# Vision tower on one core: the second pair of token tiles embedded in three rounded terms, V's weight differences made in halves

## The chip, the cores and the metric

One core of a Trainium2 chip runs the whole program. The metric is the device time in microseconds (us) of one execution; the kernel before took 295.16 us, the median of 3 runs (294.85 to 295.22).

## The reference, cut to what matters

64 images of 3x64x64 are cut into 16 patches each: 1024 tokens of 768 features. They are embedded into 256 features (a matmul with the token weights W, plus bias and position), and go through an attention layer (16 heads of 64, causal within an image), a feed-forward layer with rounded operands, a second attention layer and an int8 product.

```python
p = x.reshape(B, C, NP, PS, NP, PS).transpose(0, 1, 2, 4, 3, 5)
p = p.transpose(0, 2, 3, 1, 4, 5)
p = p.reshape(B, NP * NP, IN_FEAT)
out = jnp.einsum('bnf,of->bno', p, W) + b + pos_emb
...
h = _L0_tok_ref(x, L0_tok_W, L0_tok_b, L0_tok_pos_emb)
h = h + _L0_attn_ref(_layernorm(h, axis=-1), L0_attn_Q_w, L0_attn_Q_b, L0_attn_K_w, L0_attn_K_b, L0_attn_V_w, L0_attn_V_b, L0_attn_O_w, L0_attn_O_b)
```

Only the embedding and the start of the first attention layer are touched by the change.

## The kernel before

The 1024 tokens are 8 tiles of 128, in two halves of 4 tiles. The embedding works on pairs of tiles, s = 0 to 3. Each pair goes into one of two slots of the accumulator memory (`dslot`), which VectorE empties into `h` while it adds the bias. Each attention pass p works on one half: layer 0 is p = 0 and 1.

**Two ways to multiply.** A plain fp32 matmul (`embed_full`, L785) stands in the trace as two MATMUL records. The other way splits both operands into an upper part, rounded by ScalarE to fp32r ("hi"), and a lower part, the difference made by VectorE ("lo"), and takes three terms of one record each: hi times hi, hi times lo, lo times hi (`embed`, L798, and `split_product`, L591). Before the change the pairs s = 0 and 1 are embedded by `embed_full` and s = 2 and 3 by `embed`. For the latter ScalarE rounds the token weights in three chunks (`round_tok`, L1204) and the patches of a pair in three chunks (`round_patches`, L1209); VectorE makes the differences (`split_tok`, L1437, `split_patches`, L1442).

**Loads.** The SP queue issues all loads in the order of the list `loads` (L328): six chunks `first` (token weights and pair 0), three chunks `patches1_0` to `patches1_2` (pair 1), `tok_bias`, `pos`, pairs 2 and 3, then the weights of the first attention layer. GpSimd adds `pos` to `tok_bias` (L401), and the first emptying of a slot by VectorE waits for that.

**Weights of the first layer.** `wqkv0` lies in six pieces of 1024 columns: pieces 0, 1 and 2 are Q, K and V for the first 128 features, 3, 4 and 5 the same for the second 128. They are worked on in the order 2, 5, 0, 3, 1, 4 (L60), so V's two pieces come first. ScalarE rounds a piece (`split_hi`, L990), VectorE makes its difference (`split_lo`, L1409) and raises the semaphore `lo_ready`. TensorE projects V in 8 parts (`project_v`, L621): part n uses tile n % 4 and columns 0 to 511 of V's weights for n < 4 and columns 512 to 1023 for the rest.

**Order on each engine.** It is written out by hand, and every engine works in order.
- TensorE: warm-up, embedding of s = 0 to 3, where the transposes of the first half's normalised tiles (`turn("first", 1)`) come between the two parts of s = 3, V parts 0, 1 and 2, Q and K of head pairs 0 and 1, V part 3, the scores of unit 0 (L649), Q and K of pairs 2 and 3, V part 4, and so on. Its outputs other than `dslot` go round a ring of four banks that ScalarE empties.
- VectorE (from L1483): differences of the token weights, `embed(0, 0)`, statistics, differences of pairs 2 and 3 with `embed(0, 1)`, statistics and `normalise(0, 0)` between them, V's two pieces, the lower part of the transposed x (`split_x`, L1459) for four tiles, the other four pieces, `embed(1, 0)` and `embed(1, 1)`, statistics of the second half (`statistics(1)`, which ends in `veps`, L1310), `split_w1` (L1465), then the softmax of unit 0 (L1538), which needs the scores.
- GpSimd: the sum of `tok_bias` and `pos`; the power (L407) for the first half; the power for the second half as soon as `veps` of the second half is there; then four additions of the output bias to `h` (`add_bias`, L496), which wait for nothing later than that.

Of the kernel before, what the change touches and what calls it, by code (L numbers as in the profile page):

```python
# [22 lines left out]
ALU = mybir.AluOpType  # L23
ACT = mybir.ActivationFunctionType
AX = mybir.AxisListType
F32 = mybir.dt.float32
# [6 lines left out]
P = 128  # L33
IMAGES, PATCHES, D, HEADS, DH = 64, 16, 256, 16, 64
TOKENS = IMAGES * PATCHES
TILES = TOKENS // P
HALVES = 2
HT = TILES // HALVES
# [3 lines left out]
KF = FEAT // P  # L42
PAIRS = HEADS // 2
QUADS = HEADS // 4
HDIM = HEADS * DH
# [9 lines left out]
HI, LO = 0, 1  # L55
# [3 lines left out]
PIECE = KD * 3 * HDIM // PIECES  # L59
INIT_ORDER = [[2, 5, 0, 3, 1, 4], [0, 1, 3, 4, 2, 5]]  # L60
# [65 lines left out]
def build(nc, t):  # L126

    with ExitStack() as ctx:
# [6 lines left out]
        def sem(name):  # L135
            return ctx.enter_context(nc.semaphore(name))
# [138 lines left out]
        wo_lo_ready = sem("wo_lo_ready")  # L275
        hi_ready = sem("hi_ready")
        lo_ready = sem("lo_ready")
        w1_hi = sem("w1_hi")
        w1_lo = sem("w1_lo")
        h_biased = sem("h_biased")  # L280
# [264 lines left out]
        def _(pe):  # L545
# [11 lines left out]
            def d_use(key):  # L557

                n = D_AT[key]
                assert n == issued[1], key  # L560
                issued[1] += 1
                if n >= D_RING:
                    pe.wait_ge(slot_emptied[n % D_RING], n // D_RING)
                return dslot[n % D_RING], slot_full[n % D_RING]
# [56 lines left out]
            def project_v(p, n):  # L621

                c, i = n // HT, n % HT
                late, ready = None, None
                if p == 0 and n < HT:
                    pe.wait_ge(hi_ready, 2)
                    pe.wait_ge(xt_lo, n + 1)
                    if n == 0:
                        late, ready = 2, lambda: pe.wait_ge(lo_ready, 2)
                elif n == 0:  # L630
                    pe.wait_ge(lo_ready, (p // HALVES + 1) * PIECES)
                col = 2 * HDIM + c * (HDIM // 2)
                split_product(a_use((p, "v", n))[:, :], lambda a, k: xt[:, a, k, i * P:(i + 1) * P],
                              lambda b, k: wqkv[:, b, k, col:col + HDIM // 2], late, ready).then_inc(act_full, 1)
# [147 lines left out]
                                       start=(k == 0), stop=(k == KD - 1))  # L782
                mm.then_inc(act_full, 1)

            def embed_full(s):  # L785

                slot, full = d_use(("embed", s))
                for k in range(KF):
                    if s == 0:
                        pe.wait_ge(loaded[f"first{k}"], 16)  # L790
                    elif k % 2 == 0:
                        pe.wait_ge(loaded[f"patches1_{k // 2}"], 16)
                    for i in range(2):
                        x = first[:, k, D + i * P:D + (i + 1) * P] if s == 0 else patches[:, 0, k, i * P:(i + 1) * P]
                        mm = pe.matmul(slot[:, i, 0:D], x, tok_w[:, k, :], start=(k == 0), stop=(k == KF - 1))  # L795
                mm.then_inc(full, 1)

            def embed(s):  # L798

                slot, full = d_use(("embed", s))  # L800
                for part in ("hi", "lo"):
                    if part == "lo" and s == HALVES * D_OUT - 1:
                        pe.wait_ge(consts, 1)
                        turn("first", 1)
                    for g in range(KF // 2):
                        if part == "hi":
                            pe.wait_ge(tok_lo_ready, g + 1)
                            pe.wait_ge(patch_hi_ready, 3 * (s - 2) + g + 1)
                        else:
                            pe.wait_ge(patch_lo_ready, 3 * (s - 2) + g + 1)  # L810
                        for e in range(2):
                            i = 2 * s + e
                            for k in range(2):
                                if part == "hi":
                                    x = patch_hi[s][g][:, k, e * P:(e + 1) * P]
                                    pe.matmul(slot[:, e, 0:D], x, tok_hi[g][:, k, :], start=(g + k == 0), stop=False)  # L816
                                    pe.matmul(slot[:, e, 0:D], x, tok_lo[g][:, k, :], start=False, stop=False)  # L817
                                else:
                                    mm = pe.matmul(slot[:, e, 0:D], patch_lo[:, s - 1, 2 * g + k, e * P:(e + 1) * P],  # L819
                                                   tok_hi[g][:, k, :], start=False, stop=(2 * g + k == KF - 1))  # L820
                mm.then_inc(full, 1)
# [97 lines left out]
                    int8_transpose(0, i)  # L919

            warm_up()
            embed_full(0)
            embed_full(1)
            for s in range(2, HALVES * D_OUT):
                embed(s)
            def next_qk(p):
                project_qk(p, 0)
# [30 lines left out]
        def _(act):  # L958
# [248 lines left out]
                act.activation(tok_hi[g], tok_w[:, 2 * g:2 * g + 2, :], ACT.Copy).then_inc(tok_hi_ready, 1)  # L1207

            def round_patches(s, g):  # L1209
                if g == 0:  # L1210
                    act.wait_ge(loaded[f"patches{s}"], 16)
                act.activation(patch_hi[s][g], patches[:, s - 1, 2 * g:2 * g + 2, :], ACT.Copy)\
                    .then_inc(patch_hi_ready, 1)
# [2 lines left out]
            act.activation(first_use[:, :], ones[:, 0:1], ACT.Copy)  # L1216
            for g in range(KF // 2):
                round_tok(g)
            for s in range(2, HALVES * D_OUT):
                for g in range(KF // 2):  # L1220
                    round_patches(s, g)
            pieces = INIT_ORDER[0]
# [52 lines left out]
        def _(dve):  # L1275
# [133 lines left out]
            def split_lo(layer, piece):  # L1409

                cols = slice(piece * PIECE, (piece + 1) * PIECE)
                hi, lo = (wqkv[:, part, :, :].rearrange("p k n -> p (k n)")[:, cols] for part in (HI, LO))
                dve.wait_ge(hi_ready, layer * PIECES + INIT_ORDER[layer].index(piece) + 1)
                dve.tensor_tensor(lo, raw[layer][:, cols], hi.bitcast(F32), ALU.subtract).then_inc(lo_ready, 1)

            def quantise_rhs():

                dve.wait_ge(loaded["rT"], 16)
                step(dve.tensor_reduce(rmax[:, :], rT[:, :, :], AX.X, ALU.max, apply_absolute_value=True))
                settle()  # L1420
                step(dve.tensor_scalar(rscale[:, :], rmax[:, :], 1e-12, 1.0 / INT8_MAX, ALU.max, ALU.mult))
                settle()
                step(dve.reciprocal(rrec[:, :], rscale[:, :]))
                settle()
                for c in range(KD):
                    step(dve.tensor_scalar(rT[:, c, :], rT[:, c, :], rrec[:, c:c + 1], MAGIC, ALU.mult, ALU.add))
                settle()
                step(dve.tensor_scalar(rT[:, :, :], rT[:, :, :], MAGIC + INT8_MAX, MAGIC - INT8_MAX,
                                       ALU.min, ALU.max))
                settle()  # L1430
                dve.tensor_scalar(rqT[:, :, :], rT[:, :, :], MAGIC, None, ALU.subtract).then_inc(rq_ready, 1)
                dve.wait_ge(consts, 1)
                for c in range(KD):
                    last = dve.tensor_scalar(rdiag[:, c, :], ident[:, :], rscale[:, c:c + 1], None, ALU.mult)
                last.then_inc(rq_ready, 1)

            def split_tok(g):  # L1437
                dve.wait_ge(tok_hi_ready, g + 1)
                dve.tensor_tensor(tok_lo[g], tok_w[:, 2 * g:2 * g + 2, :], tok_hi[g].bitcast(F32),
                                  ALU.subtract).then_inc(tok_lo_ready, 1)  # L1440

            def split_patches(s, *gs):  # L1442
                for g in gs:
                    ks = slice(2 * g, 2 * g + 2)
                    dve.wait_ge(patch_hi_ready, 3 * (s - 2) + g + 1)
                    dve.tensor_tensor(patch_lo[:, s - 1, ks, :], patches[:, s - 1, ks, :], patch_hi[s][g].bitcast(F32),
                                      ALU.subtract).then_inc(patch_lo_ready, 1)

# [10 lines left out]
            def split_x(i):  # L1459
                dve.wait_ge(act_emptied, A["x", "first", i] + 1)  # L1460
                cols = slice(i * P, (i + 1) * P)
                dve.tensor_tensor(xt[:, LO, :, cols], xt_full[:, :, cols], xt[:, HI, :, cols].bitcast(F32),
                                  ALU.subtract).then_inc(xt_lo, 1)
# [19 lines left out]
            pieces = INIT_ORDER[0]  # L1483
            for g in range(KF // 2):
                split_tok(g)
            dve.wait_ge(tokb_ready, 1)
            embed(0, 0)
            dve.wait_ge(slot_emptied[0], 1)
# [6 lines left out]
            statistics(0)  # L1495
            normalise(0, 0)
            split_patches(3, 0, 1, 2)
            split_lo(0, pieces[0])
            split_lo(0, pieces[1])
            for i in range(HT):  # L1500
                split_x(i)
            split_lo(0, pieces[2])
            dve.wait_ge(slot_full[0], HALVES)
# [9 lines left out]
                dve.wait_ge(emptied, HALVES)  # L1513
            token_stats(1, 0, HT)
            statistics(1)
            dve.wait_ge(lo_ready, PIECES)
            split_w1()

# [242 lines left out]
```

## Time and profile before

| | |
|---|---|
| median of 3 runs | 295.16 us |
| the profiled execution: time | 293.89 us |
| the profiled execution: span from first to last instruction | 292.1 us |
| mean granted clock of TensorE | 0.997 |
| TensorE matmuls busy | 283.2 us (97% of the span) |
| VectorE busy | 220.8 us (76%) |
| ScalarE busy | 169.5 us (58%) |
| GpSimd busy | 99.4 us (34%) |
| bytes read from HBM | 15.66 MB |

The profiled execution took 1.8 us more than its span, and 1.27 us less than the median of the runs. A busy time that is near the span says which engine limits the kernel as a whole. What limits a stage has to be read from the waits of that stage.

### The profile page before, as it was taken

The page shows a single profiled execution, that of the slowest core. Times are in us where ns is not written, and L with a number is a line of the kernel's source. Part 1 is how long each engine was busy: PE and PEld are TensorE (multiplying, and loading weights), DVE is VectorE, ACT ScalarE, POOL GpSimd, SP SyncE. Part 2 cuts the span into 40 slices and gives each one's busy share as a digit, 9 for nine tenths or more (in the row PEclk, how much of TensorE's full clock was granted, in tenths as well). Part 3 has the DMA queues.
Part 4 walks back from the last instruction along what each step waited for, and adds up shares of the span by engine and source line. Part 5 has one row for each costly group of instructions (what it writes and reads, how often), then busy time and mean ns, then how long its engine had stood idle before and what let it go on. Part 6 is the DMA issues. An engine that isn't in the chain of part 4 may idle for free.

```text
span 292.1 us, 7967 instructions
## 1 busy us (share of the span) xinstructions
PE 283.2 (97%) x3417; PEld 241.2 (83%) x3420; DVE 220.8 (76%) x439; ACT 169.5 (58%) x303; POOL 99.4 (34%) x112
## 2 busy tenths in 40 slices
PE   8999999999999999999999999999999999999992
PEld 7897787879898788899888888787988888877991
DVE  1579889998669878960678589999863879987574
ACT  3378775864644366745568544675847355668332
POOL 4010340315335003635132311218634100576942
PEclk9999999999999999999999999999999999999998
DMA  6999200000000000400660000000000000000112
GB/s 227 404 408 409 90 2 2 3 2 2 0 4 0 2 3 0 147 2 2 203 266 1 0 2 1 2 2 2 2 2 2 0 2 0 3 2 2 39 38 72
DMA packets 6771, 17.22 MB, mean 59 GB/s; under 512 B 1360, under 2 KB 3024, under 8 KB 6224
## 3 DMA queue, kind: packets, MB, share of 16 engines
q1 hardware_dynamic: 6736, 16.71, 15.6%
q8 instruction: 27, 0.44, 0.6%
q14 instruction: 8, 0.07, 0.1%
HBM read 15.66 MB, written 1.05 MB: 57 GB/s over the span
## 4 chain that ended last, share of the span: by engine, by line
PE 86%; DVE 8%; ACT 3%; issue 1%; ACTq 0%; DVEq 0%; POOL 0%; POOLq 0%
PE banks L600 46%; PE dslot L716 6%; PE banks L671 5%; PE dslot L728 5%; PE dslot L717 5%; PE dslot L649 4%; PE dslot L795 4%; DVE kept L1538 3%; PE dslot L754 2%; DVE pt L1574 2%; PE banks L570 2%; PE banks L827 1%; PE dslot L819 1%; PE dslot L817 1%; PE dslot L816 1%
## 5 line engine op out<-in xcount | busy, mean ns | idle before, releaser
L600 PE MATMUL banks<-xt,wqkv 128*128 128x512 f32 x384 | 91.4, 394 | 0.0
L600 PEld LDWEIGHTS banks<-xt,wqkv 128*128 128x128 f32 x384 | 71.8, 188 | 16.1
L600 PE MATMUL banks<-wqkv,xt 128*128 128x512 f32 x192 | 50.7, 402 | 0.5 <-issue 0.5
L1574 DVE STREAM_TRANSPOSE pt<-work 32x512 f32<-32x512 f32 x64 | 45.0, 703 | 1.2
L600 PEld LDWEIGHTS banks<-wqkv,xt 128*128 128x128 f32 x192 | 34.9, 188 | 8.7 <-issue 0.6
L489 POOL TENSOR_TENSOR ot_lo<-early,ot_hi 128x512 fp32r<-128x512 f32 x16 | 20.8, 1323 | 60.3 <-ACT ot_hi L1030 60.3
L489 POOL TENSOR_TENSOR ot_lo<-ot_full,ot_hi 128x512 fp32r<-128x512 f32 x14 | 18.3, 1333 | 46.2 <-ACT ot_hi L1030 46.2
L1542 DVE TENSOR_TENSOR work<-dslot,alibi 32x512 f32<-32x512 f32 x32 | 22.0, 687 | 11.9 <-PE dslot L649 11.0
L717 PE MATMUL dslot<-wo_lo,ot_hi 128*128 128x256 f32 x128 | 30.6, 279 | 0.0
L1538 DVE COPY_PREDICATED kept<-keep,dslot 32x512 f32<-32x512 uint32 x32 | 23.7, 739 | 7.6 <-PE dslot L649 6.8
L407 POOL TENSOR_TENSOR rstd<-veps,mhalf 128x4 f32<-128x4 f32 x7 | 10.1, 1439 | 48.8 <-DVE veps L1310 48.8
L1013 ACT ACTIVATE work<-banks 128x512 f32<-128x512 f32 x24 | 14.3, 598 | 20.5 <-PE banks L600 18.7
L717 PEld LDWEIGHTS dslot<-wo_lo,ot_hi 128*128 128x128 f32 x128 | 24.1, 188 | 0.2
L600 PE MATMUL banks<-xt,w 128*128 128x512 f32 x96 | 23.0, 395 | 0.0
L600 PEld LDWEIGHTS banks<-xt,w 128*128 128x128 f32 x96 | 17.7, 188 | 3.8
L1030 ACT ACTIVATE ot_hi<-banks,bqkv 128x512 fp32r<-128x512 f32 x30 | 20.8, 695 | 0.0
L414 POOL TENSOR_TENSOR xt<-xt_full,xt 128x256 fp32r<-128x256 f32 x20 | 14.9, 782 | 10.4 <-ACT xt L975 10.4
L671 PEld LDWEIGHTS banks<-pt,work 64*64 64x64 f32 x768 | 13.6, 134 | 5.0 <-issue 4.3
L1052 ACT ACTIVATE work<-banks,b 128x512 fp8e4<-128x512 f32 x16 | 10.9, 688 | 11.1 <-PE banks L600 11.1
L671 PE MATMUL banks<-pt,work 64*64 64x64 f32 x768 | 16.4, 222 | 0.5 <-ACT early L983 0.5
L1017 ACT ACTIVATE work<-work 128x512 f32<-128x512 f32 x16 | 10.1, 629 | 11.7 <-DVE work L1553 11.6
L1004 ACT ACTIVATE early<-banks,bqkv 128x512 f32<-128x512 f32 x16 | 11.0, 688 | 9.8 <-PE banks L600 9.8
(176 smaller groups left out, 527.4 us busy)
## 6 DMA issues: line engine op xcount, KB each, us to landing
work<-wqkv_dram SPq DMA_DIRECT2D x6, 512.0 KB, 9.7
early<-wqkv_dram SPq DMA_DIRECT2D x6, 512.0 KB, 5.6
ot<-w_dram SPq DMA_DIRECT2D x2, 1024.0 KB, 16.3
early<-first_dram SPq DMA_DIRECT2D x6, 256.0 KB, 4.1
early<-patches_dram SPq DMA_DIRECT2D x2, 768.0 KB, 6.9
wo<-wo_dram SPq DMA_DIRECT2D x1, 1024.0 KB, 16.2
early<-wo_dram SPq DMA_DIRECT2D x1, 1024.0 KB, 9.9
early<-patches_dram SPq DMA_DIRECT2D x3, 256.0 KB, 5.2
```

The costliest lines, as they stand in the source:

```text
L414: pool.tensor_tensor(xt[:, LO, :, cols], xt_full[:, :, cols], xt[:, HI, :, cols].bitcast(F32), ALU.subtract).then_inc(xt_lo, 1)
L489: pool.tensor_tensor(ot_lo[layer][:, pair, :], ot_full[layer][:, pair, :], ot_hi[:, pair, :].bitcast(F32), ALU.subtract).then_inc(o_lo, 1)
L600: mm = pe.matmul(out, lhsT(a, k), rhs(b, k), start=((k, a, b) == terms[0]), stop=((k, a, b) == terms[-1]))
L671: mm = pe.matmul(out[c][e * DH:(e + 1) * DH, at:at + HP], v[pair // 4 * HT + i][rows, head * DH:(head + 1) * DH], pt[rows, unit % 2, (e * ...
L716: pe.matmul(out, ot_hi[:, k, cols], wo_hi[layer][k], start=False, stop=False)
L717: pe.matmul(out, ot_hi[:, k, cols], wo_lo[layer][:, k, :], start=False, stop=False)
L728: mm = pe.matmul(out_of(p, i), ot_lo[layer][:, k, i * P:(i + 1) * P], wo_hi[layer][k], start=False, stop=(k == PAIRS - 1 and (i % 2 == 1 o ...
L1013: act.activation(v[n], filled((p, "v", n))[:, :], ACT.Copy).then_inc(act_emptied, 1)
L1030: ins = act.activation(dst[:, pair + j, :].rearrange("p (i c k) -> p i c k", c=2, k=HP), src, ACT.Identity, bias=bqkv[layer][:, 2 * PAIRS ...
L1538: ins = dve.copy_predicated(kept[rows, q % 2, :, :], m.broadcast_to([WIN, UNIT, WIN]), src)
L1542: ins = dve.tensor_tensor(dst.rearrange("p (h i) k -> p h i k", i=HT), src.rearrange("p (h i) k -> p h i k", i=HT), m, ALU.add)
L1574: last = dve.transpose(pt[rows, q % 2, :, near], S[rows, q % 2, :, :])
```

## The change

Pair s = 1 is embedded in three terms like s = 2 and 3: 12 plain matmuls go and 36 rounded ones come, with three roundings on ScalarE and three differences on VectorE. V's two pieces are no longer split whole ahead of `split_x`: VectorE makes the difference of the columns of V parts 0 to 3 of the first piece, then `split_x(0)`, then the same of the second piece, then `split_x` of the other tiles. The other halves, for V parts 4 to 7, are made after the statistics of the second half, ahead of `split_w1`, and have a semaphore of their own, which TensorE waits for ahead of V part 4. The loads are the same.

```diff
@@ project_v
                 elif n == 0:
...
+                elif p == 0 and n == HT:
+                    pe.wait_ge(v_rest, 2)
@@ embed_full
-            def embed_full(s):
-
-                slot, full = d_use(("embed", s))
+            def embed_full():
+
+                slot, full = d_use(("embed", 0))
                 for k in range(KF):
-                    if s == 0:
-                        pe.wait_ge(loaded[f"first{k}"], 16)
-                    elif k % 2 == 0:
-                        pe.wait_ge(loaded[f"patches1_{k // 2}"], 16)
+                    pe.wait_ge(loaded[f"first{k}"], 16)
@@ embed (and split_patches alike)
-                            pe.wait_ge(patch_hi_ready, 3 * (s - 2) + g + 1)
+                            pe.wait_ge(patch_hi_ready, 3 * (s - 1) + g + 1)
@@ TensorE's order
             warm_up()
-            embed_full(0)
-            embed_full(1)
-            for s in range(2, HALVES * D_OUT):
+            embed_full()
+            for s in range(1, HALVES * D_OUT):
                 embed(s)
@@ round_patches
-                if g == 0:
+                if s == 1:
+                    act.wait_ge(loaded[f"patches1_{g}"], 16)
+                elif g == 0:
                     act.wait_ge(loaded[f"patches{s}"], 16)
@@ ScalarE's order
-            for s in range(2, HALVES * D_OUT):
+            for s in range(1, HALVES * D_OUT):
                 for g in range(KF // 2):
                     round_patches(s, g)
@@ new on VectorE
+            def split_v(c, piece):
+
+                at = piece * PIECE + c * (HDIM // 2)
+                cols = slice(at, at + HDIM // 2)
+                hi, lo = (wqkv[:, part, :, :].rearrange("p k n -> p (k n)")[:, cols] for part in (HI, LO))
+                dve.wait_ge(hi_ready, INIT_ORDER[0].index(piece) + 1)
+                return dve.tensor_tensor(lo, raw[0][:, cols], hi.bitcast(F32), ALU.subtract)
@@ VectorE's order
                 split_tok(g)
+            split_patches(1, 0, 1, 2)
             dve.wait_ge(tokb_ready, 1)
             embed(0, 0)
...
             split_patches(3, 0, 1, 2)
-            split_lo(0, pieces[0])
-            split_lo(0, pieces[1])
-            for i in range(HT):
+            split_v(0, pieces[0]).then_inc(lo_ready, 1)
+            split_x(0)
+            split_v(0, pieces[1]).then_inc(lo_ready, 1)
+            for i in range(1, HT):
                 split_x(i)
...
             statistics(1)
+            for piece in pieces[:2]:
+                split_v(1, piece).then_inc(v_rest, 1)
             dve.wait_ge(lo_ready, PIECES)
             split_w1()
```

## Rows read from the trace of the kernel before

**Rows 1.** The page's first part: busy time, share of the span, instructions.

```profile
PE 283.2 (97%) x3417; PEld 241.2 (83%) x3420; DVE 220.8 (76%) x439; ACT 169.5 (58%) x303; POOL 99.4 (34%) x112
```

**Rows 2.** The chain of waits, 0 to 70 us: start, length, what.

```profile
62.14 0.53 ACT work L1017
...
65.62 0.93 PE banks L570 x6
```

**Rows 3.** The timeline of TensorE, 0 to 40 us: start, length, what [idle before].

```profile
0.98 2.93 PE L827 MATMUL banks<-ones 128*128 128x128 f32 x12 [0.98 <-POOL ones L385]
3.70 10.89 PE L795 MATMUL dslot<-early 128*128 128x256 f32 x48
14.24 0.47 PE L816 MATMUL dslot<-w,wqkv 128*128 128x256 f32 x1
...
17.30 1.60 PE L819 MATMUL dslot<-w,patch_lo 128*128 128x256 f32 x12
...
24.55 4.44 PE L600 MATMUL banks<-wqkv,xt 128*128 128x512 f32 x18 [0.47 <-issue]
```

**Rows 4.** The timeline of ScalarE, 0 to 62 us.

```profile
7.99 0.63 ACT L1207 ACTIVATE w<-early 128x512 fp32r<-128x512 f32 x1 [0.98 <-DMA early<-first_dram]
12.51 1.67 ACT L1212 ACTIVATE wqkv<-early 128x512 fp32r<-128x512 f32 x3 [3.89 <-DMA early<-patches_dram]
```

**Rows 5.** The timeline of the SP queue, 0 to 14 us: DMA issues.

```profile
3.52 1.40 SPq L369 DMA_DIRECT2D early<-patches_dram  x3
```

**Rows 6.** The page's last part: DMA issues, KB each, median us to landing.

```profile
early<-patches_dram SPq DMA_DIRECT2D x3, 256.0 KB, 5.2
```

**Rows 7.** The timeline of VectorE, 0 to 70 us.

```profile
11.53 0.76 DVE L1453 TENSOR_TENSOR h<-dslot,tok_bias 128x256 f32<-128x256 f32 x2 [2.18 <-POOL tok_bias L401]
...
14.63 0.76 DVE L1453 TENSOR_TENSOR h<-dslot,tok_bias 128x256 f32<-128x256 f32 x2 [0.17 <-PE dslot L795]
...
19.95 1.89 DVE L1446 TENSOR_TENSOR patch_lo<-early,w 128x512 fp32r<-128x512 f32 x3
21.76 2.35 DVE L1414 TENSOR_TENSOR wqkv<-work,wqkv 128x1024 fp32r<-128x1024 f32 x2
24.03 1.42 DVE L1462 TENSOR_TENSOR xt<-xt_full,xt 128x256 fp32r<-128x256 f32 x4
...
33.45 0.17 DVE L1310 TENSOR_SCALAR veps<-moments 128x4 f32<-128x4 f32 x1
33.56 2.29 DVE L1467 TENSOR_TENSOR w<-ot,w 128x2048 fp32r<-128x2048 f32 x1
37.15 3.06 DVE L1538 COPY_PREDICATED kept<-keep,dslot 32x512 f32<-32x512 uint32 x4 [1.30 <-PE dslot L649]
```

**Rows 8.** The timeline of GpSimd, 0 to 62 us.

```profile
10.77 0.73 POOL L401 TENSOR_TENSOR tok_bias<-tok_bias,pos 128x256 f32<-128x256 f32 x1 [6.89 <-DMA pos<-pos_dram]
17.49 1.02 POOL L407 TENSOR_TENSOR rstd<-veps,mhalf 128x4 f32<-128x4 f32 x1 [6.00 <-DVE veps L1310]
33.70 3.02 POOL L407 TENSOR_TENSOR rstd<-veps,mhalf 128x4 f32<-128x4 f32 x1 [15.19 <-DVE veps L1310]
36.70 2.82 POOL L496 TENSOR_TENSOR h<-h,bo 128x256 f32<-128x256 f32 x4
```

**Rows 9.** The timeline of all engines around 201 us, in the second layer.

```profile
199.89 0.87 DVE L1553 TENSOR_TENSOR work<-work,rowmax 128x512 f32<-128x512 f32 x1
...
200.14 1.23 POOL L496 TENSOR_TENSOR h<-h,bo 128x256 f32<-128x256 f32 x1
...
200.69 1.76 DVE L1480 TENSOR_TENSOR wo_lo<-early,wo_hi 128x1024 fp32r<-128x1024 f32 x1
...
201.33 1.72 POOL L496 TENSOR_TENSOR h<-h,bo 128x256 f32<-128x256 f32 x1
```

**Rows 10.** The timeline of all engines at 91.8 us.

```profile
91.70 0.73 POOL L496 TENSOR_TENSOR h<-h,bo 128x256 f32<-128x256 f32 x1
91.76 1.22 DVE L1564 TENSOR_TENSOR work<-work,rinv 128x512 f32<-128x512 f32 x1
```

More of the change, by code:

```diff
@@ L277, in build @@
         lo_ready = sem("lo_ready")
+        v_rest = sem("v_rest")
         w1_hi = sem("w1_hi")
@@ L783, in int8_product @@
                 mm.then_inc(act_full, 1)
-            def embed_full(s):
-                slot, full = d_use(("embed", s))
+            def embed_full():
+                slot, full = d_use(("embed", 0))
                 for k in range(KF):
-                    if s == 0:
-                        pe.wait_ge(loaded[f"first{k}"], 16)
-                    elif k % 2 == 0:
-                        pe.wait_ge(loaded[f"patches1_{k // 2}"], 16)
+                    pe.wait_ge(loaded[f"first{k}"], 16)
                     for i in range(2):
-                        x = first[:, k, D + i * P:D + (i + 1) * P] if s == 0 else patches[:, 0, k, i * P:(i + 1) * P]
-                        mm = pe.matmul(slot[:, i, 0:D], x, tok_w[:, k, :], start=(k == 0), stop=(k == KF - 1))
+                        mm = pe.matmul(slot[:, i, 0:D], first[:, k, D + i * P:D + (i + 1) * P], tok_w[:, k, :],
+                                       start=(k == 0), stop=(k == KF - 1))
                 mm.then_inc(full, 1)
@@ L807, in embed @@
                             pe.wait_ge(tok_lo_ready, g + 1)
-                            pe.wait_ge(patch_hi_ready, 3 * (s - 2) + g + 1)
+                            pe.wait_ge(patch_hi_ready, 3 * (s - 1) + g + 1)
                         else:
-                            pe.wait_ge(patch_lo_ready, 3 * (s - 2) + g + 1)
+                            pe.wait_ge(patch_lo_ready, 3 * (s - 1) + g + 1)
                         for e in range(2):
@@ L1444, in split_patches @@
                     ks = slice(2 * g, 2 * g + 2)
-                    dve.wait_ge(patch_hi_ready, 3 * (s - 2) + g + 1)
+                    dve.wait_ge(patch_hi_ready, 3 * (s - 1) + g + 1)
                     dve.tensor_tensor(patch_lo[:, s - 1, ks, :], patches[:, s - 1, ks, :], patch_hi[s][g].bitcast(F32),
```

## The prediction, made blind

> **What bounds the kernel now.** I read the page first. TensorE is busy for 97% of the span [rows 1], so over the whole kernel an idle TensorE is what costs time. That says nothing about one stage, so the chain of waits comes next, from its end back to the first 70 us. After 65.62 us it runs through TensorE almost all the way. Ahead of that it doesn't: the transposes at 65.62 waited for ScalarE, whose line of work began at 62.14 with the exponential of softmax unit 2, and that one waited for VectorE [rows 2]. VectorE's timeline shows why. From 37.15 it works through one softmax unit after another, and only the first of them waited for TensorE, for 1.30 us [rows 7]. So there are two stretches. Up to 37.15 TensorE sets the time and VectorE is 1.3 us early. From 37.15 to 62.1 VectorE sets it. The later kernel hangs on the transposes at 65.62. Whatever moves the start of the first softmax moves the end by as much, and that start is the later of two things: the scores from TensorE and the end of VectorE's split_w1. Call it X; before, X = 37.15.
>
> **TensorE's side.** The plain matmuls of two pairs are 48 records from 3.70 to 14.24 [rows 3], 0.22 us each, so pair 1's 24 cost 5.2 us. A rounded one costs 0.12: 12 of them take 1.60 us, of which 0.28 is the last one's own length [rows 3]. 36 cost 4.3 us. That saves 0.9 us, if the operands are there. Pair 1's chunks are issued from 3.52 to 4.9 and land some 5.2 us later [rows 5, 6], so at 8.7, 9.2 and 9.7 (up to 10.0). ScalarE is free at 8.6 and idles until 12.51 [rows 4]; it rounds a chunk in 0.63. VectorE is idle too until 11.53 [rows 7] and makes three differences, the last from about 10.6 to 11.3. TensorE comes to pair 1 at about 9.2, uses a chunk's upper part for 1 us and comes to the lower parts at about 12. So the new work of ScalarE and VectorE lies in idle time, and I cost it at nothing for TensorE. If that cover were gone, each late chunk would cost TensorE its lateness. Pairs 2 and 3 move up with it: ScalarE has rounded pair 2 by 14.2 [rows 4], while TensorE uses the first chunk from 13.4 and the last from 15.4.
>
> The second gain is the idle 0.47 us ahead of V part 0 [rows 3]. That part waited for split_x(0), which stood behind both of V's pieces. With one half piece ahead of it split_x(0) ends at about 23.0, and TensorE comes at 23.3. V parts 1 and 2 find their lower parts ready 0.3 to 0.6 us early. The sum is 0.9 + 0.4 = 1.3 us: scores at 35.85.
>
> **VectorE's side.** Let T be the start of veps of the second half, 33.45 before [rows 7]. Three terms move it.
> 1. V's two pieces, 2.27 us (21.76 to 24.03), leave the place ahead of it, and two halves come, at 0.60 each (the three differences of the same size from 19.95 to 21.76) [rows 7]: 1.06 us earlier.
> 2. The new third difference of pair 1 (10.6 to 11.3) meets GpSimd's addition of tok_bias at 10.77 [rows 8], for which embed(0, 0) waits. The trace has what happens when the two engines meet with operations that read two operands from SBUF. The power at 33.70 took 3.02 us instead of 1.02, ending 0.87 after split_w1 [rows 7, 8]. The difference of VectorE at 91.76 took 1.22 us instead of 0.69 behind an addition that had begun 0.06 before [rows 10]. One waits until 0.15 us before the other's end. Either way embed(0, 0) is later by 0.3 to 0.6, I take 0.45. Of it 0.17 is absorbed, as embed(0, 1) waited that long [rows 7]: 0.28 later. The lower bound is nothing, should the chunk land early enough.
> 3. All the rest up to T is the same work without a wait of its own. T = 33.45 - 1.06 + 0.28 = 32.67.
>
> Behind T stood split_w1 alone, from T + 0.11 to T + 2.40. GpSimd's power, asked for at T + 0.25, waited behind it, and nobody needed it soon. Now three such operations of VectorE stand there, and GpSimd has a power and four additions for the same time, none of which waits for anything else. Who goes first when VectorE has the next instruction ready and GpSimd is waiting? One place shows it [rows 9]: the addition asked for at 200.14 waited behind VectorE's operation that ended at 200.76. VectorE's next was there at 200.69, and GpSimd still went first: the addition ended at 201.37, and the VectorE operation took 1.76 us, where one of its size takes about 1.2 (two in 2.35 [rows 7]). The next addition, at 201.33, then waited for it. They took turns. By turns:
> - first half: T + 0.11 to T + 0.80
> - power: T + 0.64 to T + 1.66
> - second half, ready at T + 0.71: T + 1.52 to T + 2.21
> - first addition: T + 2.08 to T + 2.81
> - split_w1, ready at T + 2.12: T + 2.67 to T + 4.96
>
> X = 32.67 + 4.96 = 37.63, which is 0.48 us later than before, although the scores are there at 35.85. **Gain of 1.3 us on TensorE, nothing of it at the end.** The copies of the first softmax unit read the scores from the accumulators and met additions of this kind before without growing (3.06 us for four, beside additions from 36.70 to 39.5 [rows 7, 8]), so the rest passes on unchanged.
>
> How long the power holds VectorE off is the one price that no row shows, since VectorE never started such an operation beside a running power. The bounds are 0 and its length of 1.02. I take the upper, because the additions, the nearest rows, hold for their whole length. The Trainium skill, page "SBUF — State Buffer", section "Who interferes with whom", says the same of any such pair: the one that issues first gets the shared ports for the whole instruction. By that rule the sum stays as it stands.
>
> **Sum.** The profiled execution of 293.89 us becomes 294.4. It lies 1.27 us below the median of the runs shown, 295.16, which becomes 295.6.
>
> **The rivals.**
> - *VectorE keeps its turn.* Its three operations follow each other closely and GpSimd waits for all. X = T + 0.11 + 0.60 + 0.60 + 2.29 = 36.27, 0.88 earlier: 294.3 us, or 293.9 without term 2, where TensorE's 1.3 is the limit. For it: the three are queued back to back. Against it: rows 9. The same comes out if the power holds for under 0.3 us, since its additions then come behind split_w1. Chance 0.28.
> - *Turns, but cheaper.* Term 2 is nothing, or the power holds for half its length: X between 37.1 and 37.35, so 295.1 to 295.4. Chance 0.20.
> - *Slower.* In my forecast TensorE stands still for 1.3 + 0.5 us more than before, most of it ahead of the transposes at 65.62. If the clock falls to its lower level there, the kernel is slower for good. At that level a record of 128 columns took 0.24 us in the warm-up (12 in 2.93), against 0.22 for 256 columns at the full one [rows 3]. A stretch as long as the warm-up's, 2.9 us, at half speed would cost 1.5 us more: 297.1. It decides if the idle time comes in one piece. Against it: TensorE's waits at the ring of banks on the way there split it. Chance 0.05.
> - *The change doesn't deliver on TensorE.* Late chunks eat the 0.9 us. That alone costs nothing at the end, as X is VectorE's by 1.8 us in my forecast, so it has no chance of its own.
>
> **How the numbers follow.** My forecast has 0.42, with a range of its own from 295.3 to 295.9; 0.05 is left for what I don't see. A measurement of this kernel can tell about 0.2% (0.6 us) from no change, so faster is below 294.57 and slower above 295.75. Faster: 0.28 and 0.02 of the rest. Slower: 0.4 of my own case (0.17), 0.05 for the clock, 0.03 of the rest. Same: 0.45. The range has to take in the first rival's main value, 294.3, and my own with its spread: 294.1 to 296.1.
>
> **What would show it.** Right: a power behind the second half's statistics of about 1.4 us, the second half of V's differences at about 1.5 us instead of 0.69, split_w1 at about 2.8 instead of 2.29, the first softmax starting behind split_w1 and no longer behind the scores, and V part 0 at about 23.3 with no idle time. Wrong: a power of over 3.5 us and both halves at 0.69 (then the first rival), an addition of tok_bias of 0.73 (term 2), idle time of TensorE between 9 and 14 us, or a granted clock below full near 64 us.

## The result: 0.57% faster, outside the stated range

| | before | changed |
|---|---|---|
| median of 5 runs each | 294.85 us (294.35 to 295.22) | 293.36 us (292.66 to 293.52) |
| ratio, 95% interval | | 0.9943 (0.993 to 0.9955) |
| profiled execution: time, span | 293.89, 292.1 | 293.11, 291.3 |
| start of the first softmax, X | 37.15 | 36.33 |
| start of veps of the second half, T | 33.45 | 32.84 |

I had forecast 295.6 us and got 293.36. The sign I had called likeliest, no change, is wrong: the change is clearly faster.

The timeline of VectorE in the changed kernel, to be laid beside [rows 7]:

```profile
9.79 2.02 DVE L1455 TENSOR_TENSOR patch_lo<-early,wqkv 128x512 fp32r<-128x512 f32 x3
12.43 0.76 DVE L1462 TENSOR_TENSOR h<-dslot,tok_bias 128x256 f32<-128x256 f32 x2 [0.63 <-POOL tok_bias L402]
...
15.09 0.75 DVE L1462 TENSOR_TENSOR h<-dslot,tok_bias 128x256 f32<-128x256 f32 x2
...
32.84 0.17 DVE L1311 TENSOR_SCALAR veps<-moments 128x4 f32<-128x4 f32 x1
32.92 1.29 DVE L1423 TENSOR_TENSOR wqkv<-work,wqkv 128x512 fp32r<-128x512 f32 x2
34.13 2.28 DVE L1476 TENSOR_TENSOR w<-ot,w 128x2048 fp32r<-128x2048 f32 x1
36.33 3.06 DVE L1551 COPY_PREDICATED kept<-keep,dslot 32x512 f32<-32x512 uint32 x4
```

The timeline of GpSimd, beside [rows 8]:

```profile
11.23 1.17 POOL L402 TENSOR_TENSOR tok_bias<-tok_bias,pos 128x256 f32<-128x256 f32 x1 [7.34 <-DMA pos<-pos_dram]
...
33.09 1.39 POOL L408 TENSOR_TENSOR rstd<-veps,mhalf 128x4 f32<-128x4 f32 x1 [14.12 <-DVE veps L1311]
34.45 4.65 POOL L497 TENSOR_TENSOR h<-h,bo 128x256 f32<-128x256 f32 x4
```

Lay the two beside each other. The power was asked for at 33.09 and took 1.39 us, where I had worked out 1.41: it was let in at the end of the first half, at about 33.46, and ended at 34.48. The second half ran from 33.52 to 34.2, in the middle of the power, and the pair took 1.29 us, as two of them do without GpSimd. split_w1 kept its 2.28 us, and only the additions waited for it. So the engines changed turns as forecast, and the power's turn cost VectorE nothing.

The timeline of TensorE, beside [rows 3]:

```profile
3.70 6.24 PE L794 MATMUL dslot<-early 128*128 128x256 f32 x24
9.89 0.36 PE L816 MATMUL dslot<-w,wqkv 128*128 128x256 f32 x1
...
14.28 0.28 PE L816 MATMUL dslot<-w,wqkv 128*128 128x256 f32 x1
...
22.27 1.68 PE L819 MATMUL dslot<-w,patch_lo 128*128 128x256 f32 x12
23.79 4.37 PE L601 MATMUL banks<-wqkv,xt 128*128 128x512 f32 x18
...
34.99 1.16 PE L652 MATMUL dslot<-work 64*64 64x64 f32 x64
...
64.83 0.93 PE L571 MATMUL banks<-ident,xn 128*128 128x128 f32 x6 [0.40 <-ACT ot_hi L1029]
```

Pair 1 takes 4.39 us (9.89 to 14.28), and V part 0 follows the embedding without idle time. The first softmax starts right behind split_w1 (34.13 + 2.28 = 36.41, less the 0.08 by which two such instructions overlap). The scores hardly held it up less: they end at 36.15, and before, where they decided, the first softmax began 0.17 us after their end (36.98 and 37.15). That would be 36.32. So the two limits on X meet within 0.01 us here. The transposes at 64.83 still wait for the line that starts at X. They are 28.50 us behind it, against 28.47 before.

The chain of waits ahead of X has changed engines. Before, it ran through TensorE:

```profile
3.91 10.69 PE dslot L795 x48
...
24.55 11.35 PE banks L600 x48
...
37.15 0.74 DVE kept L1538
```

In the changed kernel's profile it runs through VectorE and GpSimd, back to the landing of `pos`:

```profile
5.46 5.62 DMA pos<-pos_dram
11.23 1.18 POOL tok_bias L402
...
34.20 2.07 DVE w L1476
36.33 0.73 DVE kept L1551
```

There is a gap in these numbers. X moved by 0.82 us and the span by 0.8, but the medians by 1.49. The experiments had to explain both the free turn and this gap.

### The profile page after: what moved, and what is told of

It is laid out like the page before. It is cut to its first block, busy times and chain, and to the rows that moved or that the text cites. A ratio compares the mean times of both kernels' runs of the same rounds, so it can differ in the third digit from the quotient of the medians.

```text
span 291.3 us, 8006 instructions
## 1 busy us (share of the span) xinstructions
PE 282.7 (97%) x3432; PEld 241.4 (83%) x3432; DVE 222.7 (76%) x444; ACT 171.5 (59%) x306; POOL 100.0 (34%) x112
## 3 DMA queue, kind: packets, MB, share of 16 engines
HBM read 15.66 MB, written 1.05 MB: 57 GB/s over the span
## 4 chain that ended last, share of the span: by engine, by line
PE 74%; DVE 15%; ACT 3%; issue 3%; DMA 2%; SPq 1%; POOL 1%; DVEq 0%; ACTq 0%; POOLq 0%
PE banks L601 42%; PE dslot L719 5%; PE banks L674 5%; PE dslot L731 5%; PE dslot L720 5%; PE dslot L652 4%; DVE kept L1551 3%; PE dslot L757 2%; DMA pos<-pos_dram 2%; DVE pt L1587 2%; SPq L370 1%; PE banks L571 1%; DVE patch_lo L1455 1%; DVE wqkv L1415 1%; DVE xn L1322 1%
## 5 line engine op out<-in xcount | busy, mean ns | idle before, releaser
L408 POOL TENSOR_TENSOR rstd<-veps,mhalf 128x4 f32<-128x4 f32 x7 | 8.5, 1208 | 47.4 <-DVE veps L1311 47.4
L497 POOL TENSOR_TENSOR h<-h,bo 128x256 f32<-128x256 f32 x16 | 15.4, 995 | 9.0 <-DVE xn L1322 9.0
L1016 ACT ACTIVATE work<-work 128x512 f32<-128x512 f32 x16 | 10.1, 629 | 11.7 <-DVE work L1566 11.7
```

The costliest lines, as they stand in the source:

```text
L497: ins = pool.tensor_tensor(h[:, i, :], h[:, i, :], bo[layer][:, :], ALU.add)
```

## The experiments

**Both halves of the change alone, and GpSimd's additions in the power's place.** Three kernels beside the changed one on one chip.

e1_embed_only: V's pieces whole again, and TensorE's wait for `v_rest` out.

```diff
-            split_v(0, pieces[0]).then_inc(lo_ready, 1)
-            split_x(0)
-            split_v(0, pieces[1]).then_inc(lo_ready, 1)
-            for i in range(1, HT):
+            split_lo(0, pieces[0])
+            split_lo(0, pieces[1])
+            for i in range(HT):
...
-            for piece in pieces[:2]:
-                split_v(1, piece).then_inc(v_rest, 1)
```

> The changed kernel with V's two pieces split whole again, so pair 1 in three terms is the only edit left. Theory (VectorE holds V part 0 back through split_x(0), and the new difference delays tok_bias): TensorE's 0.9 us are eaten ahead of V part 0, whose idle time grows from 0.47 to over 1 us; V part 0 starts at 24.6 to 25.0 and the kernel is within 0.3 us of before. Rival (the two parts of the change add up, each worth about half): 0.7 to 0.9 us faster than before.

Measured: 294.47 us against 294.68 before, ratio 0.9986 (0.9974 to 0.9998). Its timeline of TensorE has the gain eaten ahead of V part 0:

```profile
3.91 6.35 PE L792 MATMUL dslot<-early 128*128 128x256 f32 x24
...
25.28 4.43 PE L601 MATMUL banks<-wqkv,xt 128*128 128x512 f32 x18 [1.06 <-issue]
```

V part 0 lies at 25.28, a little outside the 24.6 to 25.0 expected, since the loads of this execution were late too (its addition of tok_bias began at 11.55). The idle time of 1.06 is the expected one, and so is the small effect. The embedding alone is worth almost nothing.

e2_halves_only: the kernel before with the halves and `v_rest` of the change, both pairs 0 and 1 in plain fp32.

```diff
-            split_lo(0, pieces[0])
-            split_lo(0, pieces[1])
-            for i in range(HT):
+            split_v(0, pieces[0]).then_inc(lo_ready, 1)
+            split_x(0)
+            split_v(0, pieces[1]).then_inc(lo_ready, 1)
+            for i in range(1, HT):
...
+            for piece in pieces[:2]:
+                split_v(1, piece).then_inc(v_rest, 1)
```

> The kernel before with V's differences in halves, pair 1 still in plain fp32. Theory: the idle 0.47 us ahead of V part 0 goes, the first softmax still waits for the scores, 0.45 us faster than before. Rival (parts of equal worth): 0.7 to 0.9 us faster.

Measured: 294.07 us, ratio 0.9978 (0.9969 to 0.9988), so 0.6 us faster, between the two expectations. The interval (0.35 to 0.9 us) holds both. The idle time ahead of V part 0 is gone, and the first softmax, at 36.94, still waits for the scores: it comes 0.16 us after their end.

e3_adds_first: in the changed kernel, the four additions ahead of the power. What the additions wait for, the load of `bo0` and the normalised first half, is waited for ahead of them, and the later four go.

```diff
                 pool.wait_ge(var_ready, k + 1)
+                if k == 1:
+                    for i in range(HT):
+                        ins = pool.tensor_tensor(h[:, i, :], h[:, i, :], bo[0][:, :], ALU.add)
+                    ins.then_inc(h_biased, 1)
                 pool.tensor_tensor(rstd[:, half * HT:(half + 1) * HT], veps[:, :], mhalf[:, :], ALU.pow)\
...
-                if p < PASSES - 1:
+                if 0 < p < PASSES - 1:
                     add_bias()
...
             power(0, 0)
+            pool.wait_ge(loaded["bo0"], 16)
+            pool.wait_ge(xn_ready, 1)
             power(1, 1)
-            pool.wait_ge(loaded["bo0"], 16)
             attention(0, 1)
```

> The changed kernel with GpSimd's four additions of the output bias asked for ahead of the power of the second half, so that additions instead of the power stand between VectorE's three operations. Theory A (the two engines take turns, and only the power lets VectorE through at once): second half of V's differences about 1.3 us, split_w1 about 2.8 us, first softmax 1.1 us later than in the changed kernel, the kernel 1.0 to 1.2 us slower than the changed one. Theory B (VectorE's queued operations keep their turn whatever GpSimd has): both at their own length, same time as the changed kernel, the first addition over 3.5 us long.

Measured: 294.4 us, ratio 0.9984 (0.9974 to 0.9995), which is 1.4 us slower than the changed kernel on the same chip (294.4 against 292.96). All engines around 34 us in its timeline (two narrow stretches):

```profile
33.01 2.17 POOL L410 TENSOR_TENSOR h<-h,bo 128x256 f32<-128x256 f32 x2 [14.21 <-DVE veps L1316]
...
33.35 1.23 DVE L1428 TENSOR_TENSOR wqkv<-work,wqkv 128x512 fp32r<-128x512 f32 x1
...
34.00 1.18 POOL L410 TENSOR_TENSOR h<-h,bo 128x256 f32<-128x256 f32 x1
34.51 2.82 DVE L1481 TENSOR_TENSOR w<-ot,w 128x2048 fp32r<-128x2048 f32 x1
...
35.14 2.79 POOL L410 TENSOR_TENSOR h<-h,bo 128x256 f32<-128x256 f32 x1
```

Here the turns cost what I had worked out for them: the second half 1.23 instead of 0.69, split_w1 2.82 instead of 2.28. The first softmax starts at 37.25, 1.1 us later than in e4_after_again (below), and the spans differ by as much (292.2 and 291.1). The 1.4 us of the medians is more than the 1.0 to 1.2 expected. Theory A holds. That VectorE "keeps its turn", as my first rival had it, is out: it doesn't when an addition waits.

e4_after_again is the changed kernel without an edit.

> The changed kernel itself, beside the three others on one chip. If the landing of the first loads differs from execution to execution, its tok_bias addition and V part 0 start some tenths of a us from 11.23 and 23.79. Time 1.2 to 1.7 us below before.

Measured: 292.96 us, ratio 0.9939 (0.9925 to 0.9954), 1.7 us faster than before; tok_bias at 11.04, V part 0 at 23.58, first softmax at 36.13. Alone the two parts bring 0.2 and 0.6 us, together 1.7. They need each other: TensorE can only use its 0.9 us if split_x(0) comes earlier, and VectorE has to shed work ahead of T to keep up. The two limits on X met here too: the scores end at 35.95, and split_w1 at 36.21.

**How long does a power hold VectorE off?** e6_long_power puts a power of 32 elements ahead of the real one; its result is not used.

```diff
                 pool.wait_ge(var_ready, k + 1)
+                if k == 1:
+                    pool.tensor_tensor(longpow[:, :], ones[:, 0:32], ones[:, 32:64], ALU.pow)
```

> The changed kernel with one more power on GpSimd, of 32 elements a partition (its result is not used), between the statistics of the second half and the power that is used. Theory (a power holds VectorE off only for the moment in which it reads): the added power takes well over 1 us and VectorE's second half and split_w1 keep their own length of 0.69 and 2.28 beside it. Rival (the power had been let in only between the two, or holds for a share of its length): one of the two grows by that share, a us or more. The 4-element power itself served at the end of the first half in both.

Measured by its timelines of VectorE and GpSimd:

```profile
33.73 0.74 DVE L1426 TENSOR_TENSOR wqkv<-work,wqkv 128x512 fp32r<-128x512 f32 x1
34.39 2.28 DVE L1479 TENSOR_TENSOR w<-ot,w 128x2048 fp32r<-128x2048 f32 x1
...
40.39 0.94 DVE L1569 TENSOR_TENSOR work<-kept,rowmax 128x512 f32<-128x512 f32 x1
41.26 0.82 DVE L1325 TENSOR_SCALAR xn<-h,moments,rstd 128x256 f32<-128x256 f32 x1
...
42.00 1.89 DVE L1325 TENSOR_SCALAR xn<-h,moments,rstd 128x256 f32<-128x256 f32 x3
```

```profile
33.29 5.81 POOL L410 TENSOR_TENSOR longpow<-ones 128x32 f32<-128x32 f32 x1 [14.11 <-DVE veps L1314]
39.08 1.00 POOL L411 TENSOR_TENSOR rstd<-veps,mhalf 128x4 f32<-128x4 f32 x1
40.05 3.37 POOL L500 TENSOR_TENSOR h<-h,bo 128x256 f32<-128x256 f32 x4
```

The power took 5.8 us. Of VectorE's two operations beside it, one took 0.06 more than the 0.68 of the changed kernel and the other kept its 2.28. So the power holds VectorE off for at most 0.1 us. That it too was let in at the end of the first half, at about 33.65, is taken from the 4-element power, which ended at 34.48, long before split_w1 did; no run shows 32 elements beside an idle VectorE. The kernel itself was slower (294.75 us, one run), for another reason: the additions came 5.6 us later and met the softmax and the normalisation. Of the 1.7 us in the span (293.0 against 291.3) 0.26 lie ahead of X, at 36.59, and 1.4 behind it, about what the rows from 40.39 to 43.89 grew by (0.25 and 1.25).

**Why did the medians move by more than the profiles?** e5_before_again and e9_before_third are the kernel before, without an edit.

> The kernel before itself, with a profile of its own. Theory (the profiled execution that the prediction rests on had early loads): the addition of tok_bias starts at 11.0 to 11.3 instead of 10.77, plain matmuls end and the first softmax starts 0.3 to 0.5 us later than 14.24 and 37.15, span 292.4 to 292.9. Rival: the same times as in the profile before, span 292.1.

> The kernel before once more. Theory (its first profile had unusually early loads, the second ordinary ones): the last plain matmul and the first softmax lie near the second profile, 38.0 for the softmax, span 292.7 to 293.2. Rival (the load times scatter evenly about the first profile): softmax near 37.2, span near 292.1.

Spans 293.0 and 292.6, against 292.1 in the profile that the prediction rests on. In e5 the addition of tok_bias began at 11.16, as expected, but the delays were larger than expected: 0.87 us instead of 0.3 to 0.5, and the span is just above its range. The timeline of TensorE in e5_before_again:

```profile
3.81 11.65 PE L795 MATMUL dslot<-early 128*128 128x256 f32 x48
15.11 0.47 PE L816 MATMUL dslot<-w,wqkv 128*128 128x256 f32 x1
...
23.28 1.68 PE L819 MATMUL dslot<-w,patch_lo 128*128 128x256 f32 x12
25.42 4.44 PE L600 MATMUL banks<-wqkv,xt 128*128 128x512 f32 x18 [0.47 <-issue]
```

and of VectorE in e5_before_again:

```profile
15.49 0.76 DVE L1453 TENSOR_TENSOR h<-dslot,tok_bias 128x256 f32<-128x256 f32 x2 [0.60 <-PE dslot L795]
...
38.02 3.07 DVE L1538 COPY_PREDICATED kept<-keep,dslot 32x512 f32<-32x512 uint32 x4 [1.30 <-PE dslot L649]
```

and one line of VectorE's in e9_before_third:

```profile
15.07 0.75 DVE L1453 TENSOR_TENSOR h<-dslot,tok_bias 128x256 f32<-128x256 f32 x2
```

The plain matmuls took 11.65 us instead of the 10.89 of [rows 3], V part 0 came at 25.42 instead of 24.55, and X was 38.02 instead of 37.15; in e9 it was 37.67. The 38.0 expected for e9 was missed by 0.3, its span by 0.1, but both lie on the side of the theory. TensorE waits for the chunks of pair 0 at the very start, these land some tenths of a us earlier or later from execution to execution, and in the kernel before that goes through to X: the plain matmuls gave way to the rounded ones 0.87 and 0.41 us later in e5 and e9 than in the first profile (15.11 and 14.65 against 14.24), and X came 0.87 and 0.52 later. The first profiled execution, 293.89 us, is below every one of the 29 executions of the kernel before that were timed beside e1 to e4 (293.91 to 295.49). The changed kernel's profile has late chunks: its pair 1 starts at 9.89. Compared with e5, where pair 1 starts at about 10.0 (24 records of 0.213 before 15.11), V part 0 is 1.63 us earlier, X 1.69 and the span 1.7; compared with e9 the span is 1.3 earlier. That brackets the 1.5 and 1.7 of the medians.

**Is there more to take?** e7_bias_on_vector moves the addition of pos to VectorE. e8_bias_and_wo0_later adds another order of the output weights' differences, and e10_wo0_later has that order alone.

```diff
-            pool.wait_ge(loaded["tok_bias"], 16)
-            pool.wait_ge(loaded["pos"], 16)
-            pool.tensor_tensor(tok_bias[:, :], tok_bias[:, :], pos[:, :], ALU.add).then_inc(tokb_ready, 1)
...
             split_patches(1, 0, 1, 2)
+            dve.wait_ge(loaded["tok_bias"], 16)
+            dve.wait_ge(loaded["pos"], 16)
+            dve.tensor_tensor(tok_bias[:, :], tok_bias[:, :], pos[:, :], ALU.add).then_inc(tokb_ready, 1)
```

```diff
                 softmax_shift(p, 1)
-                if p == 0:
-                    split_wo0(0)
...
                 softmax_shift(p, 2)
                 if p == 0:
+                    split_wo0(0)
                     split_wo0(1)
```

> The changed kernel with the addition of pos to tok_bias made by VectorE, so that nothing meets the third difference. Theory: embed(0, 0) starts at about 11.5 instead of 12.2, embed(0, 1) then waits for TensorE and T comes 0.4 us earlier, but the scores of unit 0 become the limit, so the first softmax gains only about 0.2 us and the kernel 0.1 to 0.2 us against the changed one. Rival (term 2 counts in full): 0.4 us or more against the changed one.

> The kernel of e7_bias_on_vector with the first difference of the output weights moved from between unit 1's shift and finish to behind unit 2's shift, beside the second one. Theory (VectorE's line from the first softmax to the exponential of unit 2 sets when the transposes near 64 us run): the line is 0.3 us shorter, the transposes' idle time of 0.3 to 0.4 us goes, 0.2 to 0.4 us faster than e7_bias_on_vector. Rival: no gain, since VectorE waits for the exponential instead.

> The changed kernel with the first difference of the output weights moved behind unit 2's shift, nothing else. Theory: the exponential of unit 2 comes 0.3 us earlier after the first softmax, the transposes wait for it 0.3 us less, 0.2 to 0.4 us faster than the changed kernel. Rival: TensorE is at most 0.1 us behind that point anyway, no difference.

Measured: 293.36 us (ratio 0.9949, 0.9935 to 0.9962), 293.22 (0.9947, 0.9931 to 0.9963) and 293.36 (0.9961, 0.9946 to 0.9977). None is told apart from the changed kernel's 293.36 and 292.96. For e7 my theory had the place wrong: embed(0, 0) started at 12.10, only 0.1 to 0.3 us earlier, because the third difference itself ended at 11.7. That the scores become the limit did happen: they end at 36.12, VectorE was free at 36.12, and X is 36.28. For e8 and e10 the idle time ahead of the transposes did go, and came back in the next unit. The chain of waits of e10:

```profile
61.20 2.27 DVE wo_lo L1483 x2
...
72.13 0.70 DVE work L1566
...
72.86 0.02 ACT work L1016
...
75.22 0.59 ACT ot_hi L1029
...
75.85 3.04 PE banks L601 x12
```

Two differences now stand ahead of unit 2's finish, so unit 3's shift comes at 72.13, ScalarE's exponential behind it, and TensorE waits for ScalarE at 75.85 in the middle of its projections, which take 6.21 us instead of 5.79. The 0.3 us are gained at 64 us and given back at 76.

## Why the prediction was wrong

**Right.** The reading of the two stretches: the end moved with X. In ten of the twelve profiles of this case the span is X plus 254.9 to 255.1 us (e2 has 255.4, for a reason that stays open, and e6 256.4 for the reason given there). Term 1 was right: from embed(0, 1) to T it is 17.75 us instead of 18.82, 1.07 less. T itself was forecast at 32.67 and measured at 32.84 and 32.64, in part by luck: embed(0, 0) came 0.90 us later than in the first profile and not 0.45, since `pos` landed later as well. TensorE's 0.9 for pair 1 is right only as a sum: against e5 it is 5.12 - 4.39 = 0.73 for pair 1 and 0.18 for pair 2, which no longer starts right behind plain matmuls (3.06 and 2.88 us for its upper part). The meeting in term 2 exists as described: the addition of tok_bias took 1.17 us instead of 0.73. The turns between the engines exist, and e3 shows their price with additions.

**The step that failed** is the price of the power: "I take the upper, because the additions, the nearest rows, hold for their whole length." Between the ends of 0 and 1.02 us the true value is near 0 (at most 0.1, e6). With it the other delay falls too, because the first addition is then asked for at 34.45, after split_w1's start at 34.13, and comes behind it. That is 1.36 us of the forecast: with a free power the same sum gives X = 36.27 and 294.3 us, the number of my first rival, whose condition "the power holds for under 0.3 us" is what happened. Its other mechanism, VectorE keeping its turn, did not. With the power free X is not VectorE's by 1.8 us: the scores and split_w1 allow it at the same time, so TensorE's gain is not lost. I treated a power of 4 elements as a long addition. An addition takes in 256 elements a partition, the powers 4 and 32, and it may be that only the reading holds VectorE off. That is my explanation, and no run tests it, as an addition of 4 elements would; the runs show only that a power of 1.0 or 5.8 us costs VectorE next to nothing.

The Trainium skill, page "SBUF — State Buffer", section "Who interferes with whom", has the pair of ports held for the whole instruction. For additions the traces agree (1.23 us instead of 0.69 in e3). For the power they don't: 0.06 us of 5.81. The measurement decides.

**A second term was mis-sized**, and it lies in the sum: "It lies 1.27 us below the median of the runs shown, 295.16, which becomes 295.6." I took the first profiled execution as an ordinary one shifted by 1.27 us, and all of its waits with it. Its early loads made X 0.5 to 0.9 us earlier than in the two other profiles of the same kernel. How much of term 2 is absorbed changes with them: embed(0, 1) waited 0.17 us for TensorE in [rows 7], 0.60 in e5 and not at all in e9. In the changed kernel it comes at 15.09, which is 0.46 later than in the first profile, 0.40 earlier than in e5 and 0.02 later than in e9. What the halves free ahead of V part 0 was also larger than I read: from the start of the last group of lower-part records to V part 0 it is 25.42 - 23.28 = 2.14 us in e5 and 1.52 in the changed kernel, 0.62 apart, where the row says 0.47 idle. TensorE's gain is 1.5 us, not 1.3. The X of the free power, 36.27, was itself near the mark (36.33 and 36.13 measured), with the luck named above; what was too low is the 37.15 from which it is subtracted. With 37.67 or 38.02 in its place, less the measured 36.33, the gain is 1.3 to 1.7 us, and that holds the 1.49 measured.

**What each cost.** The forecast was 2.3 us too high. The power's price, with the addition behind it, is 1.36 of it. Another 0.61 is left between the gain of 0.88 by the sum with a free power and the 1.49 of the medians; I put it down to the profile taken for an ordinary one. The last 0.31 is the time before: 295.16 by the three runs I had, 294.85 by the five of the comparison. The power alone would have left the result inside the range, at 294.3; the other two took it out.

**The rivals.** "Turns, but cheaper" gave 295.1 to 295.4 and is out. "Slower" by the clock didn't arise: the mean granted clock of the changed kernel's executions was 0.995 to 1.0, it was 1.00 from 60 to 70 us, and TensorE's idle time ahead of the transposes was 0.40 us. Of "the change doesn't deliver on TensorE" nothing was seen, though the chunks were late: TensorE had no idle time in pair 1.

## What to carry to other kernels

When GpSimd and VectorE meet, do not price the turn by how long the GpSimd instruction runs: here additions held VectorE off for their length and powers hardly at all. Where a price has only bounds and decides the sign, rows of another kind of instruction are a weak reason for one end. Take at least two profiles of a kernel before you subtract from one, or read the first waits for loads as a range. Two edits that each bring little can bring much together, if each removes the wait that ate the other's gain: e1 and e2 sum to 0.8 us, the change to 1.5 to 1.7.

## What the runs showed of the hardware that I had not expected

A power on GpSimd over 32 elements a partition took 5.8 us in e6, against 1.02 for 4 elements; by my estimate some 0.4 of it is waiting for its turn (33.29 to 33.65). VectorE ran two-operand differences beside it at all but full speed: 0.74 us instead of 0.68, and 2.28 as without it.

GpSimd's additions also slow down VectorE's normalisation, which reads one tensor from SBUF and two values a partition: beside them in e6 three of them took 1.89 us instead of 1.05 in the changed kernel, and the one before 0.82 instead of 0.41. The Trainium skill, page "SBUF — State Buffer", section "Who interferes with whom", names tensor_scalar, the instruction of this normalisation, among the operations that can use both pairs of ports and so contend with GpSimd. The slowed rows of e6 agree. The undisturbed length does not settle whether it used both: three took 1.05 us, as long as three two-operand differences of the same 256 elements (1.09 from 23.76 in the changed kernel), so what it shares with the additions stays open.
